# Expert weights spread over the partitions by way of DRAM, with a half-width FIR stage and new orders of the first pass and of attention

## The chip, the cores and the metric

The kernel runs on one core of a Trainium2 chip. The time is the device time of one execution in microseconds (us). Engines are named as in the profile: PE (TensorE matmul; PEld its weight load), DVE (VectorE), ACT (ScalarE), POOL (GpSimd), SP (SyncE, which here only issues DMAs; its queue is SPq). A float32 matmul appears as two PE instructions; the counts in the rows are instructions.

## The reference, cut to what matters

There are B = 16 sequences, each 512 image tokens and 32 text tokens long (L = 544), with C = 256 channels.

```
h   = tokenise(x), txt                                 # 8 projections of 128 x 512 a block
# layer, part 1: normalise, q k v with a 4-tap causal convolution, delta rule over 17 chunks of 32
short, long, wide = fir(v, 3 taps), fir(v, 31), fir(v, 64)
o   = gated mix of short, long, wide, delta, v  -> o @ o_w.T
# layer, part 2: 16-head causal attention with a shared latent key, then the experts
att = softmax(mask(q k^T / 8)) v -> @ Wo
probs = softmax(x @ Wgate + bias); top 2 of 8, normalised -> comb[n, e]
out = shared(x) + sum_e comb[:, e] * (silu(x Wg[e]) * (x Wu[e])) Wd[e]
```

`comb` is the routing weight: one number for each token and expert. In the kernel tokens lie along the free axis, so that number is needed on all 128 partitions.

## The kernel before, in words

Every engine runs a program written out by hand; signals (semaphores with a count for each sequence) are the only order between engines. There are three stages.

**First pass** (lines 800 to 970 for PE; to 2318 us). `body(i, order)` runs once for each of 16 sequences. Its skeleton is the delta rule's 42 groups (`DELTA`): chunk steps of the current tile beside the inversion for the next tile. `placed()` puts the front parts of sequence i+1 into these groups: `turn` (8 transposes of x to channels, L806), `project` (16 matmuls of 512 columns, L817), `mean`, `squares`, `recip`, `qkv`, `conv`, `beta`, `short`, `turned`. Turns stand in groups 0 to 3, projections in 4 to 12, qkv in 21 to 32. The first sequence's front runs alone ahead of body 0; the last body has no front.

**Middle stage: the 31- and 64-tap FIRs** (L986). V holds v for 8 sequences in 9 overlapping windows and all 256 channels; for each channel one matmul multiplies a 128 x 128 Toeplitz block of its taps (TZ, loaded from the DRAM tensor TZD, 16 channels of 1 MB at a time, a ring of four) with its 72 columns. DVE and ACT take turns in copying six channels from PSUM back over V (L1896, L1522). Then SP stores the result (L720 and L722, four DMAs a sequence) and loads the next half (L708 and L710, 640 and 512 KB). There are two such halves, 8 sequences each. SP issues in order: taps, V, the remaining taps, a wait for the last evictions, stores, a wait for all stores.

**Second pass** (from 2702 us), 16 times `attention(i)` and `rest(i, True)`; `rest` also carries the gate and mix of sequence i+1. In `attention`, eight query blocks m are projected (L1119) into PSUM banks 0 and 1 or 2 and 3 in turn, scaled by ACT (L1580), swapped by PE (L1130) and rotated by DVE (L2026 to L2030, `qT`). After all eight come 26 score units: PE scores (L1150), DVE mask and maximum (`top`, L2043, L2050), ACT exp (`soften`, L1603), transposes (L1184) and copies (L2056, L1617), products with the values (L1195) in bank 6, and `heads_out` (L2069), which empties bank 6 and stands two units after a tile's last.

In `rest`, the shared expert's and expert 0's products (`gate_up`, L1264) run while DVE works out `comb` in `gq`. Then PE turns `gq` (L1274), ACT copies it to `cT` (L1643), and PE spreads each expert's row over 128 partitions by a product with a one-hot column of the identity, in two rounds of four experts and one for the last 32 tokens:

```
last = mm(PS[:, 4 + q, :], ident[rows, 32*q+e : 32*q+e+1].to_broadcast([E, P]), cT[rows, 0:512], ...)
```

(L1286, L1291). ACT and DVE copy each from PSUM into `cb` (L1652, L1671, L2130). Only then follow the 18 expert units of the two token halves, shared expert first in each: gate_up(n), ACT silu (L1667), DVE products with up and with `cb` (L2146, L2147), down product (L1327). DVE puts one step of the next sequence's mix (L1971 first) behind each of the units 0 to 8.

## Time and profile before

| | us |
|---|---|
| median of 3 runs | 6512.4 (6507.15 to 6514.8) |
| the profiled execution, own time | 6499.07 |
| its span, first to last instruction | 6497.3 |
| first pass ends, middle stage, second pass starts | 2317.6, to 2711.9 (DVE's first use of F) |
| mean granted TensorE clock | 0.879 |
| PE, DVE, ACT, POOL busy | 5604.7, 3500.0, 2422.2, 1324.2 |

Rows of windows read: start:end and length in us, then busy us and (instructions) of PE, PEld, DVE, ACT and POOL, then PE's granted clock (1.00 is 2.4 GHz, 0.50 is 1.2 GHz), the DMA engines' busy share, and GB/s. Rows of a timeline read: start, length, engine, line, operation, output<-input, shape, count, and in brackets the idle time before it and who ended it. Groups read: line, engine, operation, shapes, count | busy us, mean ns of one | idle time before and its cause. A PE instruction's length is its latency; back-to-back ones overlap, so their pace is the distance of starts.

### The profile page before, as it was taken

The page shows a single profiled execution, that of the slowest core. Times are in us where ns is not written, and L with a number is a line of the kernel's source. Part 1 is how long each engine was busy: PE and PEld are TensorE (multiplying, and loading weights), DVE is VectorE, ACT ScalarE, POOL GpSimd, SP SyncE. Part 2 cuts the span into 40 slices and gives each one's busy share as a digit, 9 for nine tenths or more (in the row PEclk, how much of TensorE's full clock was granted, in tenths as well). Part 3 has the DMA queues.
Part 4 walks back from the last instruction along what each step waited for, and adds up shares of the span by engine and source line. Part 5 has one row for each costly group of instructions (what it writes and reads, how often), then busy time and mean ns, then how long its engine had stood idle before and what let it go on. Part 6 is the DMA issues. An engine that isn't in the chain of part 4 may idle for free.

```text
span 6497.3 us, 95998 instructions
## 1 busy us (share of the span) xinstructions
PE 5604.7 (86%) x38488; PEld 4386.6 (68%) x38488; DVE 3500.0 (54%) x6361; ACT 2422.2 (37%) x6323; POOL 1324.2 (20%) x1031
## 2 busy tenths in 40 slices
PE   3999999999999865369889988988998998898898
PEld 2777877778777765347667666756766665676676
DVE  4445544455544510255665667567566666656654
ACT  2555555555555510022332333233233334323323
POOL 0000000000000000141441343244144324414422
PEclk7999989999889955579999999989989899899998
DMA  2111111111111146400000000000000000000000
GB/s 107 61 41 58 41 45 61 41 58 41 41 61 31 38 152 197 111 21 28 9 20 28 25 8 25 28 8 22 28 25 8 25 25 11 22 28 18 11 28 4
DMA packets 190570, 267.29 MB, mean 41 GB/s; under 512 B 76560, under 2 KB 158736, under 8 KB 185392
## 3 DMA queue, kind: packets, MB, share of 16 engines
q1 hardware_dynamic: 190128, 261.14, 12.4%
q8 instruction: 308, 5.05, 0.3%
q14 instruction: 134, 1.10, 0.1%
HBM read 178.93 MB, written 98.96 MB: 43 GB/s over the span
## 4 chain that ended last, share of the span: by engine, by line
PE 74%; DVE 14%; ACT 5%; issue 3%; SPq 2%; POOL 1%; DMA 1%; POOLq 0%; DVEq 0%; ACTq 0%
PE PS L1264 7%; PE PS L909 4%; PE PS L1150 4%; PE PS L1327 4%; PE PS L1119 4%; PE PS L894 3%; PE PS L986 3%; PE PS L817 3%; DVE arena L2050 3%; PE PS L1184 3%; PE PS L1195 3%; PE PS L942 2%; PE PS L837 2%; PE PS L1034 2%; DVE arena L2056 2%
## 5 line engine op out<-in xcount | busy, mean ns | idle before, releaser
L1603 ACT ACTIVATE arena<-PS,arena 128x256 f32<-128x256 f32 (+4 forms) x1088 | 572.6, 545 | 511.1 <-DVE arena L2050 510.2
L2286 POOL TENSOR_SCALAR arena<-arena 128x100 f32<-128x100 f32 x17 | 8.3, 487 | 2743.3 <-DVE arena L2201 2740.8
L1150 PE MATMUL PS<-arena 64*128 64x256 f32 (+3 forms) x2048 | 420.3, 523 | 116.9 <-ACT arena L1603 68.6
L1861 DVE TENSOR_TENSOR arena<-arena,PS 128x512 f32<-128x512 f32 (+1 forms) x320 | 193.6, 605 | 531.8 <-PE PS L909 530.7
L1184 PEld LDWEIGHTS PS<-cst,arena 128*128 128x128 f32 (+1 forms) x2880 | 325.7, 146 | 199.8 <-issue 147.4
L2050 DVE TENSOR_REDUCE arena<-PS 128x2 f32<-128x1024 f32 (+4 forms) x416 | 443.1, 1065 | 14.4
L1184 PE MATMUL PS<-cst,arena 128*128 128x128 f32 (+1 forms) x2880 | 401.4, 289 | 54.5 <-ACT arena L1603 31.7
L1667 ACT ACTIVATE arena<-PS 128x272 f32<-128x272 f32 x288 | 114.3, 397 | 731.0 <-PE PS L1264 731.0
L2056 DVE COPY arena<-PS 128x512 f32<-128x512 f32 (+1 forms) x544 | 347.0, 681 | 20.5 <-PE PS L1184 17.8
L1264 PE MATMUL PS<-arena,w_wg 128*128 128x272 f32 x1152 | 335.1, 416 | 0.0
L1327 PE MATMUL PS<-arena,w_wd 128*128 128x272 f32 x1152 | 332.1, 415 | 0.5 <-DVE arena L2147 0.5
L1195 PE MATMUL PS<-arena 128*32 128x128 f32 x5760 | 245.1, 289 | 97.1 <-DVE arena L2069 92.3
L2043 DVE TENSOR_TENSOR PS<-PS,cst 128x256 f32<-128x256 f32 (+2 forms) x352 | 193.5, 550 | 248.0 <-PE PS L1150 247.4
L986 PE MATMUL PS<-arena 128*128 128x72 f32 x1024 | 219.0, 406 | 119.7 <-DMA arena<-VD 119.7
L1264 PE MATMUL PS<-arena,w_wu 128*128 128x272 f32 x1152 | 321.0, 402 | 0.0
L909 PE MATMUL PS<-arena 128*128 128x128 f32 (+1 forms) x2560 | 309.5, 265 | 12.2 <-ACT arena L1466 12.2
L894 PE MATMUL PS<-arena 128*128 128x128 f32 (+1 forms) x2560 | 307.0, 264 | 9.7 <-ACT arena L1462 9.7
L1150 PEld LDWEIGHTS PS<-arena 64*128 64x128 f32 x2048 | 176.7, 215 | 201.2 <-ACT arena L1603 92.8
L909 PEld LDWEIGHTS PS<-arena 128*128 128x128 f32 (+1 forms) x2560 | 276.2, 179 | 42.2 <-ACT arena L1466 24.9
L894 PEld LDWEIGHTS PS<-arena 128*128 128x128 f32 (+1 forms) x2560 | 278.4, 178 | 35.3 <-issue 27.4
L986 PEld LDWEIGHTS PS<-arena 128*128 128x128 f32 x1024 | 218.6, 333 | 120.2 <-DMA arena<-VD 120.2
L2270 POOL TENSOR_TENSOR arena<-arena 128x640 f32<-128x640 f32 (+9 forms) x400 | 292.5, 731 | 31.3
(269 smaller groups left out, 12090.5 us busy)
## 6 DMA issues: line engine op xcount, KB each, us to landing
arena<-FT SPq DMA_DIRECT2D x17, 2560.0 KB, 9.2
FT<-arena SPq DMA_DIRECT2D x80, 512.0 KB, 3.8
arena<-x SPq DMA_DIRECT2D x16, 2048.0 KB, 7.6
arena<-TZD SPq DMA_DIRECT2D x32, 1024.0 KB, 4.8
TZD<-WRD SPq DMA_DIRECT2D x128, 128.0 KB, 4.8
arena<-VD SPq DMA_DIRECT2D x16, 640.0 KB, 9.3
arena<-hnD SPq DMA_DIRECT2D x17, 544.0 KB, 3.6
hD<-arena SPq DMA_DIRECT2D x16, 544.0 KB, 3.6
```

What stands on the lines that cost most here:

```text
L894: last = mm(PS[0:n, 4, P * hh:P * hh + n], XT[0:n, hh, 0:n], X[0:n, hh, 0:n], start=True, stop=True)
L909: last = mm(PS[0:n, 6, P * hh:P * hh + n], X[0:n, hh, 0:n], R[0:n, hh, 0:n], start=True, stop=True)
L986: last = mm(PS[:, n % 8, BATCH * NWIN * (c - c0):BATCH * NWIN * (c - c0 + 1)], TZ[:, (half * (C // GROUP) + c // GROUP) % RING, c % GROUP, ...
L1150: last = mm(PS[:, 2 * (n % 2) + e, w * r:w * r + w], qT[rows, m, tok(t)], kz[rows, 0:w], start=True, stop=True)
L1184: last = tr(PS[0:NT[k] if t == 4 else P, bank, P * s:P * s + P], src, ident)
L1195: last = mm(PS[NOPE * s:NOPE * s + NOPE, 6, P * b:P * b + P], vt[0:n_k, k, :], prT[0:n_k, q % 6, P * s:P * s + P], start=k == 0, stop=k == ...
L1264: last = mm(PS[:, bank, 0:HALF], w[:, e, b, :], xn[:, b, cols(a)], start=b == 0, stop=b == KB - 1)
L1327: last = mm(PS[:, 6 + m, 0:HALF], wd[:, e, P * m:P * m + P], gu[:, (n - 1) % 2, :], start=e == MOE[0], stop=e == MOE[-1])
L1603: last = A(dst, src, ACT.Exp, bias=nmax[:, t % 2, at:at + 1], accum_out=rsum[:, t % 2, at:at + 1])
L2050: RED(dst, row, AX.X, ALU.max, negate=True).then_inc(max_done.sem, 1)
L2056: CP(prT[0:n_k, q % 6, :], PS[0:n_k, TURN[q % 3], :]).then_inc(pT_v.sem, 1)
L2270: TT(q3[:, :, 0:w], q3[:, :, 0:w], q3[:, :, w:2 * w], ALU.add).then_inc(st_level.sem, 1)
```

## The change

The one-hot products and their copies go. SP stores `cT` (8 partitions x 544) to a DRAM tensor CD and loads it back, repeated over the 128 partitions, in three DMAs (experts 0 and 1 of the first token half, its other six, all eight of the second half). Each unit waits for the load that brings its weights. With it come three more edits: the FIR stage handles 16 sequences and 128 channels in a half (144 columns a matmul, 256 matmuls in place of 512, V loads and stores of half the width and twice the number, seven of the V loads ahead of the first pass's end, taps once); the first pass's front reaches two sequences ahead; in attention the query blocks come in another order and score unit 0 stands among them.

```diff
+SPREAD = ((0, 0, 2), (0, 2, E), (1, 0, E))
+QORDER = (0, 4, 1, 5, 2, 6, 3, 7)
+def query_bank(n):
+    return 2 * (n % 2) if n < 4 else 2
...
# placed(): project, turn, mean ... of the sequence ahead (2 = two ahead)
+        at = (37, 37, 38, 38, 39, 39, 40, 40, 41, 41, 0, 1, 2, 4, 6, 8)[n]
+        put(pe, at, 2 if at > 8 else 1, "project", n // 8, n % 8)
+    put(pe, 10, 1, "mean")
+        at = [17 + 5 * (2 * n + a) // 4 for a in range(2)]      # qkv
+        put(pe, 34 + k // 3, 2, "turn", k)
-        put(pe, min(k // 2, 3), 1, "turn", k)
-        put(pe, 4 + n * 9 // 16, 1, "project", n // 8, n % 8)
-    put(pe, 14, 1, "mean")
...
# SP, first pass of the last sequence, ahead of the wait for o_done
+                    sp.wait_ge(*conv_done(i, 6))
+                    for early in range(EARLY_V):        # 7
+                        load_v(0, early)
...
# SP, middle stage
+            for s in range(EARLY_V, nseq):
+                load_v(0, s)
+            for n in range(ntaps + RING):
+                load_taps(n)
+            for s in range(nseq):
+                store_lw(0, s)
+            for s in range(nseq):
+                sp.wait_ge(*lw_out[s // 4](1, 0))
+                load_v(1, s)
...
# PE, middle stage
-                        last = mm(PS[:, n % 8, BATCH * NWIN * (c - c0):...], TZ[...], V[:, :, c], ...)
+                        last = mm(PS[:, n % 8, nseq * NWIN * (c - c0):...], TZ[...], V[:, :, c], ...)
...
# SP, second pass
+            def routing(i):
+                sp.wait_ge(*cT_done(i, 1))
+                sp.dma_start(CD, cT[0:E, :]).then_inc(cT_out.sem, 16)
+                sp.wait_ge(*cT_out(i, 16))
+                for q, (a, e0, e1) in enumerate(SPREAD):
+                    sp.dma_start(cb[:, e0:e1, cols(a)], CD...[:, e0:e1, cols(a)].to_broadcast([P, e1 - e0, HALF]))
# refill(j): load_hn, routing(j - 1), load_f
...
# PE, attention
+                            pe.wait_ge(*q_done(i, m - 1 if m < 4 else m))
+                    if m == 5:
+                        pe.wait_ge(*qT_done(i, 4))
+                        scores(i, 0)
# DVE: top(i, 0) behind block 4; ACT: soften(i, 0) behind block 6
-                    if n - 2 in LAST:
-                        heads_out(LAST.index(n - 2))
+                    if n - 1 in LAST:
+                        heads_out(LAST.index(n - 1))
...
# PE, rest
-                if front:
-                    gate_turn(j)
                 pe.wait_ge(*comb_done(i, 1))
                 for t in range(T): tr(... gq ...)
+                if front:
+                    gate_turn(j)
-                for r in range(2):                       # L1286, L1291 and their waits
-                    for q in range(4): mm(...)
# ACT: spread_copies(0), spread_copies(1) and the copy of L1671 go
# DVE: gq written once, not four times (L2123); the four copies of L2130 go; gate_weights follows gate_shift
-                        dve.wait_ge(*cb_act(i, 5))
-                        dve.wait_ge(*cb_dve(i, 4))
+                        dve.wait_ge(*cb_in[...](i, 16))
```

## Rows read from the trace of the kernel before

**Rows 1.** The page, chain that ended last, by engine (SPq is SP's queue).
```profile
PE 74%; DVE 14%; ACT 5%; issue 3%; SPq 2%; POOL 1%; DMA 1%; POOLq 0%; DVEq 0%; ACTq 0%
```

**Rows 2.** Windows of the middle stage: busy us (count), clock, DMA share, GB/s.
```profile
2317.60:2360.40 42.80, 0.01 (x1) 0.01 (x1) 0.00 (x0) 0.00 (x0) 0.00 (x0) 0.50 0.98 332
2360.40:2469.90 109.50, 109.49 (x512) 109.29 (x512) 12.92 (x23) 11.91 (x24) 0.00 (x0) 0.50 0.43 144
2469.90:2546.30 76.40, 0.00 (x0) 0.00 (x0) 0.46 (x1) 0.00 (x0) 0.00 (x0) 0.50 0.92 254
...
2656.00:2711.90 55.90, 0.00 (x0) 0.00 (x0) 4.04 (x8) 0.22 (x2) 0.00 (x0) 0.50 0.86 217
```

**Rows 3.** Timeline of ACT: first instruction of the first body and of the sixteenth.
```profile
151.39 0.40 ACT L1502 ACTIVATE arena<-arena 128x256 f32<-128x256 f32 x1
...
2198.68 0.42 ACT L1502 ACTIVATE arena<-arena 128x256 f32<-128x256 f32 x1 [1.49 <-PE PS L952]
```

**Rows 4.** Windows of one body and of the last (from 2198.7).
```profile
1118.00:1222.00 104.00, 99.74 (x694) 82.35 (x693) 54.84 (x120) 53.48 (x131) 0.00 (x0) 0.98 0.18 58
1222.00:1244.70 22.70, 19.93 (x132) 16.06 (x132) 8.92 (x22) 10.50 (x30) 0.00 (x0) 0.55 0.01 1
2198.70:2317.60 118.90, 100.24 (x750) 86.27 (x750) 40.94 (x108) 50.10 (x132) 0.00 (x0) 0.86 0.10 29
```

**Rows 5.** Windows, the transposes of L806 alone.
```profile
1113.90:1117.90 4.00, 1.54 (x13) 1.46 (x13) 1.00 0.00 0
```

**Rows 6.** The page, group of L986, the middle stage's matmul.
```profile
L986 PE MATMUL PS<-arena 128*128 128x72 f32 x1024 | 219.0, 406 | 119.7 <-DMA arena<-VD 119.7
```

**Rows 7.** Chain in order of time: eight matmul instructions of 272 columns.
```profile
3278.96 1.83 PE PS L1264 x8
```

**Rows 8.** Timeline of SP's queue: eight TZD copies of 128 KB.
```profile
1119.84 9.24 SPq L669 DMA_DIRECT2D TZD<-WRD  x8
```

**Rows 9.** Window over those copies.
```profile
1125.00:1130.00 5.00, 5.00 (x25) 3.18 (x24) 1.39 (x5) 1.53 (x4) 0.00 (x0) 1.00 1.04 263
```

**Rows 10.** Timeline of SP's queue in the middle stage: one store pair.
```profile
2477.59 1.95 SPq L720 DMA_DIRECT2D FT<-arena  x1
2479.57 0.64 SPq L722 DMA_DIRECT2D FT<-arena  x1
```

**Rows 11.** Groups of instructions, 2230 to 2850 us: the evictions.
```profile
L1896 DVE COPY arena<-PS 128x432 f32<-128x432 f32 (+1 forms) x48 | 26.8, 557 | 312.0 <-PE PS L986 312.0
```

**Rows 12.** Timeline of all engines, start of a sequence's scores.
```profile
3332.45 2.08 PE L1150 MATMUL PS<-arena 64*128 64x256 f32 x8 [3.96 <-ACT arena L1603]
```

**Rows 13.** Timelines of DVE and PE, a tile's last copies.
```profile
3115.73 0.70 DVE L2043 TENSOR_TENSOR PS<-PS,cst 128x512 f32<-128x512 f32 x1 [0.80 <-PE PS L1150]
...
3118.21 0.68 DVE L2069 TENSOR_TENSOR arena<-PS,arena 128x512 f32<-128x512 f32 x1
...
3119.03 1.08 PE L1195 MATMUL PS<-arena 128*32 128x128 f32 x16 [2.32 <-DVE arena L2069]
```

**Rows 14.** Timeline of PE around the routing.
```profile
3218.03 0.77 PE L1274 MATMUL PS<-cst,arena 128*128 128x128 f32 x5
...
3229.25 2.18 PE L1327 MATMUL PS<-arena,w_wd 128*128 128x272 f32 x4
3231.22 2.02 PE L1264 MATMUL PS<-arena,w_wg 128*128 128x272 f32 x4
...
3234.83 1.08 PE L1327 MATMUL PS<-arena,w_wd 128*128 128x272 f32 x4
```

**Rows 15.** Timelines of ACT and DVE, same place.
```profile
3220.38 1.28 ACT L1531 ACT_TABLE_LOAD   x1
...
3226.61 3.09 DVE L1971 TENSOR_TENSOR arena<-arena 128x1024 f32<-128x1024 f32 x2
```

**Rows 16.** DMA issues: tensor, queue, count, KB, us to landing.
```profile
arena<-hnD SPq DMA_DIRECT2D x17, 544.0 KB, 3.6
...
out<-arena SPq DMA_DIRECT2D x16, 32.0 KB, 2.8
```

More of the change, by code:

```diff
@@ new lines, in placed @@
+    put(pe, 10, 1, "mean")
+    put(dve, 11, 1, "mean")
+    put(act, 12, 1, "mean")
+    put(pe, 13, 1, "squares")
+    put(act, 13, 1, "squares")
+    for k in range(4):
+        put(dve, 14 + k, 1, "recip", k)
+    put(act, 17, 1, "recip", 3)
+    for n in range(6):
+        at = [17 + 5 * (2 * n + a) // 4 for a in range(2)]
+        for a in range(2):
+            put(pe, at[a], 1, "qkv", n, a)
+            put(act, at[a], 1, "qkv", n, a)
+            for j in (2 * a, 2 * a + 1):
+                put(dve, at[a] + 2, 1, "conv", n, j)
+        put(act, at[1] + 3, 1, "conv", n, CONV - 1)
@@ L157, in placed @@
+    for a in range(2):
+        put(pe, 31 + a, 1, "beta", a)
+    put(act, 33, 1, "beta", 1)
+    put(pe, 34, 1, "bturn")
+    put(act, 34, 1, "bturn")
+    for k in range(9):
+        put(pe, 34 + k // 3, 2, "turn", k)
+        put(act, 34 + k // 3, 2, "turn", k)
     for n in range(2 * FIRS[0]):
-        put(dve, 35 + n, 1, "short", n // 2, n % 2)
+        put(dve, 34 + n, 1, "short", n // 2, n % 2)
     return pe, act, dve
 PLACED = placed()
-FRONT = [[part[1:] for group in engine for part in group if part[0]] for engine in PLACED]
@@ L166, in schedule, with front_parts @@
-def schedule(engine, front):
+def front_parts(engine, ahead):
+    return [part[1:] for group in PLACED[engine] for part in group if part[0] == ahead]
+def schedule(engine, ahead):
     order = []
@@ L170, in schedule @@
         order += [("delta",) + part for part in group]
-        order += [part for part in PLACED[engine][n] if front or not part[0]]
+        order += [part for part in PLACED[engine][n] if part[0] <= ahead]
     return order
@@ L611, in build @@
         groups = []
-        for g0 in range(0, C, GROUP):
+        for g0 in range(0, CW, GROUP):
             for c0 in range(g0, g0 + GROUP, PER_BANK):
@@ L683, in _, with load_taps @@
-            sp.wait_ge(*s_out(nseq, 0))
-            sp.wait_ge(*d_out(nseq, 0))
+            ntaps = CW // GROUP
+            def load_taps(n):
+                if n >= RING:
+                    done = n - RING
+                    last = max(g for g in range(ngroup) if groups[g][0] < GROUP * (done % ntaps + 1))
+                    sp.wait_ge(fir_ps.sem, done // ntaps * ngroup + last + 1)
+                sp.dma_start(TZ[:, n % RING].rearrange("p c m -> p (c m)"),
+                             TZD[:, GROUP * n:GROUP * n + GROUP].rearrange("p c f m -> p (c f m)")).then_inc(tz_in[n % RING].sem, 16)
@@ L742, in _ @@
             load_hb(0)
+            for q in range(2, 4):
+                sp.wait_ge(*lw_out[q](2, 0))
             def refill(j):
@@ L1509, in _ @@
             prepare_a(ACT.Sqrt)
-            for part in FRONT[1]:
-                front(0, *part)
-            for i in range(nseq - 1):
-                body(i, ON_ACT_A)
-            body(nseq - 1, LAST_ACT)
+            for q, ahead in ((0, 2), (0, 1), (1, 2)):
+                for part in front_parts(1, ahead):
+                    front(q, *part)
+            for i in range(nseq):
+                body(i, ORDER[1][min(2, nseq - 1 - i)])
             def window(half, g):
@@ L1882, in body @@
                         front(i + what, *k)
-            for part in FRONT[2]:
-                front(0, *part)
-            for i in range(nseq - 1):
-                body(i, ON_DVE)
-            body(nseq - 1, LAST_DVE)
+            for q, ahead in ((0, 2), (0, 1), (1, 2)):
+                for part in front_parts(2, ahead):
+                    front(q, *part)
+            for i in range(nseq):
+                body(i, ORDER[2][min(2, nseq - 1 - i)])
             def window(half, g):
@@ L2126, in rest @@
                     gate_shift(i, j)
[L2127 to L2132 removed]
+                    gate_weights(i, j)
                 def result_half(a):
```

346 lines of the change are left out of this document (152 added, 194 removed).

## The prediction

> **What bounds the kernel now.** I read the chain first: PE carries 74% of it [rows 1], so removed PE work counts unless a wait takes its place. Then each stage by windows, since each has its own limit. In the middle stage PE works only in two stretches of 109.5 us, at 1.2 GHz, weight loads as busy as matmuls; in the other three (42.8, 76.4 and 55.9 us) it waits for DMA [rows 2]. A first-pass body takes (2198.68 - 151.39) / 15 = 136.5 us [rows 3]: PE nearly always busy, at 0.98 of full clock for 104 us and at 0.55 for the last 22.7. The last body, with no front, still takes 118.9 us, so the front costs only some 18 us [rows 4]. In the second pass the timelines show three places at which PE stands or runs slowly, each touched by the change [rows 12 to 15].
>
> **Middle stage.** (a) Matmuls. 1024 instructions of 72 columns take 219 us, 214 ns each [rows 6]. Eight of 272 columns take 1.83 us at 2.4 GHz, 0.84 ns a column [rows 7]; by that, 72 columns at 1.2 GHz would take 121 ns. So the weight load, 109.29 us busy of 109.50 [rows 2], sets the 214 ns. The change halves the loads: 512 instructions of 144 columns, 121 ns each at 2.4 GHz or 242 ns at 1.2 GHz, that is 62 or 124 us. The trace does not show this shape. I take the high level, because in the bodies PE held 0.98 with wide and narrow matmuls back to back [rows 4], and add 5 us for two cold starts: 219 - 67 = 152 us gained (95 at the low level). Evictions keep their shape of 432 elements: 557 ns on either of two engines [rows 11] against 3 x 2 x 121 = 726 ns of PE for a bank, so they stay hidden; without that cover they would set 557/2 ns a bank, less than PE. Taps, 1 MB for 16 x 2 x 121 ns = 3.9 us, need 270 GB/s of the 332 shown [rows 2], and only once.
>
> (b) First load. Before, 4 MB of taps and 8 x 1152 KB of V, 13.6 MB at 332 GB/s, are the 42.8 us [rows 2]. Seven of sixteen half loads now run under the last body; PE waits for nine (576 KB each) and the first tap block: 6.4 MB, 19 us and 2 of latency. Gained 21 us. If the early ones were not hidden, their 4.1 MB would cost 12 us back.
>
> (c) Stores and loads. A store pair of 544 KB takes 1.95 + 0.64 us of SP's queue, about 2.7 from pair to pair [rows 10]; 16 pairs are the 42 us between evictions and the next loads. The bytes of a half are the same after, in twice the pieces of half the length (512 B). I take the time as set by bytes: eight TZD copies of 128 KB in pieces of 256 B went at 263 GB/s [rows 8, 9]. The wait for all stores becomes a wait by group, and F's load starts before the last store has landed: about one landing of 3 us [rows 16] saved twice, 6 us. The other end: if time goes with pieces, stores cost 2 x 42 us more, the second V load 26, the first 16, in all some 127 us.
>
> The Trainium skill (DMA: Bandwidth & Descriptors, "Measured") gives 138 GB/s for 64 KB and 341 for 1 MB and asks for 1 MiB a DMA. By its fit, an estimate, a V pair of 576 KB would take 5.3 us against 6.6 for one of twice the bytes, so a half's DMAs 1.6 times as long. The 263 GB/s at 128 KB [rows 9] speak against it.
>
> Middle stage: 152 + 21 + 6 = 179 us gained.
>
> **First pass.** Nothing is removed; 32 turns (13 took 1.54 us [rows 5]; 3.8 us) and ten of sixteen projections (20 instructions of 512 columns at 0.84 ns, 8.6 us) go from the crowded first groups to groups 34 to 41, the stretch at 0.55, where matmuls are few and 32 wide [rows 4]. At most, all of what the low clock costs comes back: 22.7 / 2 = 11 us a body. At worst the turns, which now stand directly behind `bturn` and wait for ACT's copy of it, hold up the chunk chain queued behind them on PE; I bound that by 3 us, since the tail's PE stood only 22.7 - 19.9 = 2.8 us in all [rows 4]. I take 5 us for 14 bodies, between the ends, less 12.4 us for turn and projections of sequence 1, now done ahead of body 0 under nothing: 58 us gained (-54 to 142). SP's queue moves load_x(1) ahead of the first stores; later x loads wait for turns already issued, and hide. DVE's recip and conv move with qkv, no closer together than before.
>
> By the Trainium skill (TensorE: Matmul & The Clock Gate, Part 4) transposes do not raise the clock. Here 13 of them, among other matmuls, ran at 1.00 right after the cold stretch [rows 5]. By the rule only the projections would warm the tail, 3 instead of 5 us a body.
>
> **Attention.** Before, scores of units 0 and 1 wait for all eight query blocks, and unit 2 waits 3.96 us for exp of unit 0 [rows 12]. After, mask, maximum and exp of unit 0 run under blocks 4 to 7. That costs: DVE rotates block 5 about 0.6 us later, ACT's copy of block 7 waits behind exp of unit 0 (2.7 us), and blocks 4 to 7 share one bank pair, so each projection waits for the copy before it (0.15 us a block). I follow the engines through and get exp of unit 2 about 2.2 us earlier. `heads_out` one unit earlier: PE waited 2.32 us for it, behind a copy that ends 0.7 us sooner and is needed anyway, while DVE had 0.80 us free ahead [rows 13]; so 0.7 us at three tiles. Sum 4.3 us x 16 = 69 us gained. Ends: all waits gone, (3.96 + 3 x 2.32) x 16 = 175; or DVE and ACT, more loaded under the projections, lose 2 us: -32.
>
> **Routing.** Before: from the turns of gq (3218.03) to the down product of expert 0 (3234.83) 16.8 us [rows 14], filled with one-hot products, copies and, from 3221 on, work at the low clock. After, PE turns gq (done 3218.7), then gate_turn; ACT's copy of cT ends at 3219.6, then exp, table load [rows 15] and silu to 3222.8; down product of the shared expert at 3223.2 instead of 3229.25; gate_up(2) behind it. DVE: unit 0 to 3223.2, mix step 3.09 us, slowed by POOL as before [rows 15], unit 1 from 3226.3. The weights: CD written like a 32 KB store, 2.8 us, one load like hnD's, at most 3.6 [rows 16], with 0.4 of issue: 3226.4. So the transfer is just covered by the mix step; without that cover its 6.8 us would be bare. Expert 0's products end at 3229.2, POOL's work slowing the second one again: 5.6 us before 3234.83. PE stands twice in this stretch and stays at the low clock about as long as now; I take off 1.1 us. 4.5 us x 16 = 72 us gained. Ends: 3231.2 - 3218.8 = 12.4 us (198 us) if all that lies between goes, nothing if the load comes 4.5 us late. On SP's queue `routing` stands behind hb and hn loads, long issued, and ahead of F's load, which waits for DVE 25 us later. The other loads (2.2 MB in all, 7 us at 332 GB/s) are needed later still. The last sequence has no mix to cover them: about 5 us once.
>
> **Sum.** 179 + 58 + 69 + 72 = 378 us off the profiled execution's 6499.07, which lies 13.3 under the median; off the median of 6512.4 it gives 6134 us.
>
> **Rivals.**
> 1. FIR stays at 1.2 GHz: 57 us of the gain go, 6191 us. For it: that clock held through both halves with PE busy throughout [rows 2]. Chance 0.12.
> 2. DMAs go by pieces (or by transfers, as the skill's table has it): 127 us go, 6261 us. Against it rows 9; for it, that the stretch of stores and F's load reaches only 217 GB/s [rows 2]. 0.10.
> 3. The first pass gains nothing or loses 3 us a body: 70 to 112 us go, 6204 to 6246. For it: PE is busy throughout, and its chain is tight. 0.13.
> 4. The routing load is not hidden; DVE waits 4.5 us and more: 6206 us and up. For it: the cover is 0.1 us short even as costed. 0.11.
> 5. Slower: 128 partitions read the same 17 KB, and if that goes at a crawl, DVE waits for it, and PE behind DVE. Without routing the rest gives 306 us, 19 us a sequence; from 23.6 us later than costed the kernel is slower. At 30 us late it takes 6134 + 30 x 16 = 6614 us. No row shows such a read; 0.04.
> The case as summed, 6060 to 6200 us by itself: 0.50.
>
> **Numbers.** 6134 is the likeliest case's. The range 6040 to 6262 holds that case, rivals 1 to 3 and the near part of 4, leaves out some 0.15, and reaches below for first pass or attention near their good ends. 0.2% (13 us) is about what a measurement of this kernel can tell from no change. Faster 0.95, same 0.01, slower 0.04.
>
> **What would show it.** L986: 512 instructions, a clock of 1.00, some 31 us a half; the gap between halves near 73 us; first matmul 21 us after the first pass ends. Bodies of 131 us with a shorter cold stretch. Unit 2's scores and L1195 without their waits of 3.96 and 2.32 us. Down product of expert 0 about 11 us after the turns of gq, and DVE's wait for the load of cb near nothing. The forecast is wrong if L986 stays at 0.50, if V loads double their time, or if DVE waits long for CD's loads.

## The result, and the profile after

The changed kernel takes 6253.4 us (median of 4 runs, 6247.2 to 6286.7; a fifth on record took 6268.6) against 6513.6 for the kernel before in the same measurement (6507.2 to 6515.2). The ratio is 0.9615, 95% interval 0.9585 to 0.9645: 260 us off the median, where 378 us were forecast. The profiled execution is the slowest of the four, 6286.68 us with a span of 6284.9 us and a mean granted clock of 0.920; against the 6499.07 us of before that is 212 us. The stages below are profile against profile.

| stage | before, us | after, us | gained | forecast |
|---|---|---|---|---|
| first pass, to its last PE work | 2317.6 | 2353.5 | -35.9 | 58 |
| middle stage, to DVE's first use of F | 394.3 | 304.3 | 90.0 | 179 |
| second pass | 3785.4 | 3627.1 | 158.3 | 141 |

The chain of the page, by engine: ACT's share rises from 5% to 8% [rows 1].

```profile
PE 70%; DVE 16%; ACT 8%; SPq 2%; issue 2%; POOL 1%; DMA 1%; POOLq 0%; DVEq 0%; ACTq 0%
```

Two starts of body on ACT, the first and the sixteenth [rows 3]; then windows of one long body (306 to 448), of one short body (448 to 583), and of the cold stretch in the long one [rows 4].

```profile
168.29 0.41 ACT L1533 ACTIVATE arena<-arena 128x256 f32<-128x256 f32 x1
...
2236.13 0.42 ACT L1533 ACTIVATE arena<-arena 128x256 f32<-128x256 f32 x1 [1.49 <-PE PS L996]
```

```profile
306.00:448.00 142.00, 131.25 (x900) 106.02 (x901) 69.00 (x154) 74.61 (x179) 0.00 (x0) 0.92 0.15 47
448.00:583.00 135.00, 125.22 (x900) 102.30 (x900) 68.96 (x154) 74.28 (x179) 0.00 (x0) 0.97 0.16 49
412.00:436.00 24.00, 21.83 (x126) 15.87 (x126) 4.66 (x11) 11.86 (x29) 0.00 (x0) 0.51 0.00 1
```

The first body starts at 168.3 and not at 151.4. The fifteen bodies take (2236.13 - 168.29) / 15 = 137.9 us where they took 136.5. They come in two kinds: 135 us at a clock of 0.97, and some 142 us at 0.92, with a stretch at 0.51.

The middle stage, windows of the first load, of each half's matmuls and of the gap between them [rows 2], and the group of the matmul [rows 6].

```profile
2353.50:2378.80 25.30, 0.00 (x0) 0.02 (x1) 0.41 (x1) 0.00 (x0) 0.00 (x0) 0.50 1.05 293
2378.80:2442.10 63.30, 63.28 (x256) 53.23 (x256) 14.04 (x23) 14.46 (x24) 0.00 (x0) 0.98 0.44 158
2442.10:2530.30 88.20, 0.00 (x0) 0.00 (x0) 0.40 (x1) 0.13 (x1) 0.00 (x0) 0.51 0.91 220
...
2593.50:2657.80 64.30, 0.28 (x2) 0.00 (x0) 4.09 (x8) 1.89 (x3) 0.00 (x0) 0.53 0.77 193
```

```profile
L1030 PE MATMUL PS<-arena 128*128 128x144 f32 x512 | 126.6, 424 | 113.7 <-DMA arena<-VD 88.4 <-DMA arena<-TZD 25.3
```

The clock is 0.98 and 0.96, as forecast, and weight loads are no longer busy throughout (53.23 of 63.28 us). But each matmul instruction still takes 63.28 / 256 = 247 ns (246 from start to start once they run), where 121 were forecast. The loss is in the matmul itself. The first load is 25.3 us where it was 42.8; the gap is 88.2 us, longer than the 76.4 of before.

SP's queue in that gap, one store pair [rows 10].

```profile
2468.70 0.91 SPq L679 DMA_DIRECT2D FT<-arena  x1
2469.65 0.64 SPq L681 DMA_DIRECT2D FT<-arena  x1
```

A store pair, with half the bytes, comes every 1.63 us, against 2.7 before: 32 pairs are 52 us, where 16 pairs took 42. The V loads behind them take 35.7 us for 30.3, and the wait of 3.5 us for the last store to land is gone. These three make the 11.8 us by which the gap grew.

The routing in the second pass, timelines of PE, DVE and POOL in the same place as [rows 14, 15]. L1321 turns `gq`, L1358 is a down product (shared expert, expert 0, expert 1), L1109 the turn of the mix.

```profile
3152.13 0.83 PE L1321 MATMUL PS<-cst,arena 128*128 128x128 f32 x5
...
3158.15 2.18 PE L1358 MATMUL PS<-arena,w_wd 128*128 128x272 f32 x4 [4.50 <-DVE arena L2166]
...
3163.89 1.18 PE L1358 MATMUL PS<-arena,w_wd 128*128 128x272 f32 x4
...
3168.98 1.19 PE L1358 MATMUL PS<-arena,w_wd 128*128 128x272 f32 x4 [2.08 <-DVE arena L2164]
...
3190.24 1.09 PE L1109 MATMUL PS<-cst,arena 128*128 128x128 f32 x8
```

```profile
3158.01 4.46 DVE L1991 TENSOR_TENSOR arena<-arena 128x1024 f32<-128x1024 f32 x2
...
3163.76 4.22 DVE L1991 TENSOR_TENSOR arena<-arena 128x1024 f32<-128x1024 f32 x2
```

```profile
3157.40 6.13 POOL L2349 TENSOR_TENSOR arena<-arena 128x1024 f32<-128x1024 f32 x4 [21.31 <-DVE arena L1977]
3163.61 4.09 POOL L2353 TENSOR_TENSOR arena<-arena 128x1024 f32<-128x1024 f32 x2
```

Expert 0's down product stands 3163.89 - 3152.13 = 11.8 us behind the turns of `gq`, as forecast (11.2; before 16.8). But the turn of the mix stands 38.1 us behind them, where it stood 39.0. The 5.0 us won at expert 0 shrink to 2.7 at expert 1 and to 1.2 at expert 2 (3173.24 by the same view; before, 3237.58 and 3240.33). Expert 1 waits 2.08 us for DVE, and behind that wait the gate_up from 3170.01 to 3173.24 takes 3.2 us where it takes 1.8 later. The slow gate_up from 3160.12 to 3163.89 is not new: it took 3.6 us before [rows 14]. The DVE mix steps take 4.46 and 4.22 us. Before they took 3.09 [rows 15] and 2.07, with a product of 2.31 us between them that takes 0.44 elsewhere. They run beside POOL's 10.2 us of work. The loads of `cb` are no part of it: the first takes 4.0 us to land (row of DMA issues: KB, us to landing) and is there some 3 us before DVE needs it. Only in the last sequence, where no mix stands in between, did DVE wait for it, 3.4 us once.

```profile
arena<-CD SPq DMA_DIRECT2D x16, 272.0 KB, 4.0
```

### The profile page after: what moved, and what is told of

It reads as the page before. It is cut to its first block, busy times and chain, and to the rows that moved or that the text cites. A ratio compares the mean times of both kernels' runs of the same rounds, so it can differ in the third digit from the quotient of the medians.

```text
span 6284.9 us, 93725 instructions
## 1 busy us (share of the span) xinstructions
PE 5371.3 (85%) x37464; PEld 4133.7 (66%) x37464; DVE 3488.6 (56%) x6249; ACT 2428.9 (39%) x6273; POOL 1338.0 (21%) x1031
## 4 chain that ended last, share of the span: by engine, by line
PE 70%; DVE 16%; ACT 8%; SPq 2%; issue 2%; POOL 1%; DMA 1%; POOLq 0%; DVEq 0%; ACTq 0%
PE PS L1313 7%; PE PS L953 4%; PE PS L1358 4%; PE PS L1231 4%; PE PS L861 4%; PE PS L1148 3%; PE PS L938 3%; DVE arena L2053 3%; PE PS L1242 3%; PE PS L881 3%; PE PS L986 2%; PE PS L1185 2%; ACT arena L1619 2%; PE PS L1078 2%; PE PS L1030 2%
## 5 line engine op out<-in xcount | busy, mean ns | idle before, releaser
L1148 PE MATMUL PS<-arena 64*128 64x256 f32 (+3 forms) x2048 | 386.3, 485 | 100.1 <-ACT arena L1619 77.2
L1358 PE MATMUL PS<-arena,w_wd 128*128 128x272 f32 x1152 | 339.2, 421 | 107.4 <-DVE arena L2166 70.5
L1358 PEld LDWEIGHTS PS<-arena,w_wd 128*128 128x128 f32 x1152 | 221.2, 200 | 172.5 <-DVE arena L2166 74.8
L1148 PEld LDWEIGHTS PS<-arena 64*128 64x128 f32 x2048 | 162.1, 197 | 180.7 <-ACT arena L1619 105.8
L2308 POOL TENSOR_TENSOR arena<-arena 128x100 f32<-128x100 f32 x17 | 278.0, 16352 | 2.8 <-POOL arena L2305 0.4
L1313 PEld LDWEIGHTS PS<-arena,w_wg 128*128 128x128 f32 x1152 | 234.9, 205 | 61.4 <-issue 9.1
L1313 PEld LDWEIGHTS PS<-arena,w_wu 128*128 128x128 f32 x1152 | 235.0, 204 | 54.2
```

What stands on the lines that cost most here:

```text
L1148: last = mm(PS[:, 2 * (n % 2) + e, w * r:w * r + w], qT[rows, m, tok(t)], kz[rows, 0:w], start=True, stop=True)
L1313: last = mm(PS[:, bank, 0:HALF], w[:, e, b, :], xn[:, b, cols(a)], start=b == 0, stop=b == KB - 1)
L1358: last = mm(PS[:, 6 + m, 0:HALF], wd[:, e, P * m:P * m + P], gu[:, (n - 1) % 2, :], start=e == MOE[0], stop=e == MOE[-1])
L2308: TT(st4[:, :, 1, :], ms.rearrange("p (g h) -> p g h", h=GH), powers[:, 0:1].to_broadcast([P, 100]).rearrange("p (g h) -> p g h", h=GH), A ...
```

## The experiments

Times are medians; where a ratio is given it is to the runs of the kernel before on the same chip, with its 95% interval. "Att0" is PE's first matmul of the second pass's first attention.

### The four parts by themselves

Each kernel is the one before with the lines of one part of the diff: `routing()` and what goes with it; `QORDER`, the early `scores(i, 0)` and `heads_out`; `placed()`; `CW`, `PER_BANK` and the FIR's DMAs.

> The kernel before with the routing weights sent through DRAM and nothing else of the change. The forecast's own term: 4.5 us a sequence, 72 us in all (ratio 0.989). Theory from the profile after: turns of gq to the turn of the mix shrink by only 0.3 us a sequence, so 5 us (0.999), because the nine DVE mix steps, slowed by POOL, set the end of that stretch. Rival: the 3.9 us a sequence that the profile after shows between the output projection and the turns of gq (clock) also belong to this part; then about 67 us (0.990), but found there and not behind the turns of gq.

> The kernel before with only the new order of the attention (query blocks, score unit 0 among them, heads_out one unit earlier). The forecast's own term: 4.3 us a sequence, 69 us (0.989). Theory from the profile after: 6.3 us a sequence, 100 us (0.985), and with the 3.9 us up to the turns of gq, if these belong to this part, 160 us (0.975).

> The kernel before with only the first pass's new order. The forecast's own term: 58 us gained (0.991). Theory from the profile after: the first pass ends 36 us later (1.0055), since PE waits in every body for ACT's sigmoid and for DVE, which takes back what the clock gives. Rival: the loss of the profile after came from the other parts (the seven V loads, or one execution's disturbance); then it is within 13 us of no change, or faster.

> The kernel before with only the half-width FIR stage. The forecast's own term: 179 us (0.9725). Theory from the profile after: 90 us (0.986): 512 matmul instructions at 246 ns a piece though the clock is high, first load 17 us shorter, the stretches of stores and loads 20 us longer. Rival: the rate of the matmuls hangs on the state in which the first pass leaves the chip; then the pace differs from 246 ns here.

| part alone | us | ratio | gained | forecast |
|---|---|---|---|---|
| routing | 6436.7 | 0.9896 (0.9882 to 0.9909) | 70 | 72 |
| attention | 6335.0 | 0.9736 (0.9723 to 0.9749) | 172 | 69 |
| first pass | 6544.0 | 1.0057 (1.0045 to 1.0070) | -37 | 58 |
| FIR | 6414.9 | 0.9861 (0.9847 to 0.9874) | 92 | 179 |

The parts sum to 298 us, the whole gives 260. First pass and FIR by themselves do what they do in the whole: the first pass ends 33 us later, the FIR has the same 126.6 us of matmuls. The second pass does not add. PE's timeline, cut at the first matmul of each stretch, mean of 15 sequences in us (mix: turn of the mix; next: next attention):

| kernel | attention to scores | to output projection | to turns of gq | to mix | to next | total |
|---|---|---|---|---|---|---|
| before | 31.1 | 87.8 | 35.7 | 38.4 | 37.1 | 230.1 |
| routing alone | 31.0 | 87.3 | 34.3 | 37.7 | 36.8 | 227.1 |
| attention alone | 21.5 | 91.0 | 32.0 | 38.0 | 36.7 | 219.2 |
| all four | 22.1 | 90.6 | 32.6 | 38.1 | 37.0 | 220.3 |

Attention alone has all that the four have together. Its two edits (score unit 0 among the query blocks, `heads_out` one unit earlier) were not run apart; the waits tell them apart. Its gain stands in two places. First, in the waits of PE over the second pass (us in total, times, longest), of before and then of attention alone:

```profile
PE PS L1195 <- DVE arena L2069: 92.3, 48, 2.3
PE PS L1150 <- ACT arena L1603: 68.6, 16, 4.6
```

```profile
PE PS L1112 <- ACT arena L1601: 77.3, 16, 4.8
```

The 92.3 us for DVE's copies of `heads_out` are gone; the wait of unit 2 for ACT's exp is no shorter (68.6, now 77.3). The first scores' wait for the rotations falls from 46.1 us to 20.9, by the same view. So most of this first place is `heads_out`: 5.8 us a sequence, against 1.6 for the first scores. Second, in the windows from the output projection to the turns of `gq` and from there to the mix (same sequence, the eighth; before, then attention alone, then routing alone):

```profile
4558.83:4593.59 34.76, 34.76 (x172) 26.00 (x173) 8.88 (x26) 8.04 (x13) 1.17 (x1) 0.90 0.10 33
4593.59:4632.62 39.03, 35.30 (x147) 27.06 (x145) 30.08 (x49) 8.67 (x21) 12.89 (x7) 0.83 0.20 72
```

```profile
4491.95:4523.50 31.55, 31.55 (x173) 24.32 (x174) 8.90 (x26) 8.05 (x13) 1.17 (x1) 1.00 0.13 36
4523.50:4561.36 37.86, 34.13 (x147) 26.32 (x145) 30.05 (x49) 8.69 (x21) 12.89 (x7) 0.86 0.20 74
```

```profile
4547.21:4581.46 34.25, 34.25 (x167) 25.51 (x168) 8.57 (x23) 8.04 (x13) 1.17 (x1) 0.90 0.11 33
4581.46:4619.52 38.06, 30.95 (x120) 23.89 (x118) 29.77 (x45) 6.20 (x16) 13.76 (x7) 0.87 0.38 133
```

In the first of the two windows PE is busy throughout with the same work, 172 and 173 instructions; with the new attention ahead of it the clock there is 1.00 for 0.90, which is 3.2 us. The routing alone takes 4.35 us of PE's work out of the second window (35.30 to 30.95) and gets 0.97 us: PE's waits take the rest.

### Leaving one part out

> The whole change without its new first-pass order. Theory (that order by itself lost 37 us, and its part of the kernel shares nothing with the others but the state at the end of the first pass): 6253 - 37 = 6216 us (0.955). Rival: with the seven early V loads under the last body the new order is needed to cover them; then it takes 6240 us or more.

> The whole change without the way of the routing weights through DRAM: one-hot products and copies as before. If the parts add, 6253 + 70 = 6323 us. Theory: they don't. Attention alone already has a sequence of 219.2 us, the whole change 220.3, since the stretch from the turns of gq to the turn of the mix is set by PE's two waits for DVE and the clock behind them, and the stretch ahead of it already runs at a high clock; so 6235 to 6253 us, 0.957 to 0.960, as fast as the whole or faster.

> Only the half-width FIR and the attention order, so neither the routing by DMA nor the new first pass. Theory (behind the new attention the routing's way is worth nothing: 3491.5 us with it against 3491.8 without, from the first attention to the end): 6245 us, the same as with the routing (0.959). Rival, the parts add by their single ratios: 6513 - 172 - 92 = 6249, and with routing 6179, which the 6245 measured with routing already speaks against; or the 14 us by which the kernel without routing lay above the whole show here too: 6259.

Without the first pass: 6245.3 us, 0.9591 (0.9577 to 0.9604), so the first pass costs 8 us in the whole, not 37, by the medians; by the profiles it ends at 2319.7 for 2353.5, 34 us earlier. The profiled execution of the whole is 33 us above its own median; whether its other executions, which were not traced, end the first pass as late is not shown. The rival's reason, that the new order is needed to cover the early V loads, fell: the first matmul of the FIR comes 25.2 us behind the first pass's end without that order and 25.3 with it. Without the routing: 6267.0 us, 0.9623 (0.9610 to 0.9636). FIR and attention alone: 6241.2 us, 0.9586 (0.9573 to 0.9599), against 6245.3 with the routing. So behind the new attention the routing is worth 14 us one time and costs 4 the other. Both are within what the runs of such kernels scatter. In the second pair the time from att0 to PE's last work is 3489.0 us without and 3491.5 with it. A sequence settles at 218.5 us without it; with it some sequences go at 218.5 and others in the threes of the whole change (217.7, 219.2, 221.9).

### FIR: what sets the 247 ns

> The whole change without the new first-pass order, and in the FIR stage each matmul's moving operand is 144 contiguous columns of the tap block in place of a channel's 144 columns of V, 512 bytes apart; this leaves out the true FIR product. Theory (a strided moving operand is read at half rate): a pace of 121 to 150 ns in place of 246, 51 to 64 us less in the two stretches of matmuls. Rival (weight load or clock set the pace): 246 ns as before, no gain.

> The whole change without the new first-pass order; in the FIR stage the moving operand is 144 columns of a tap block at a stride of 1, 2, 3, 4, 6, 8, 12 and 14 elements for the eight tap blocks of each half; this leaves out the true FIR product. Theory (any stride halves the rate): the 16 channels of the first block take some 32 x 134 ns = 4.3 us, all others 32 x 246 ns = 7.9 us. Rival (the stride of exactly 128 elements is the bad one): all blocks 4.3 us, or the time rises with the stride.

```diff
-  TZ[..., c % GROUP, :], V[:, :, c],
+  TZ[..., c % GROUP, :], TZ[:, r].rearrange("p c m -> p (c m)")[:, 126 * (c % GROUP):... + 144],   # contiguous
+  TZ[..., c % GROUP, :], TZ[:, r].rearrange("p c m -> p (c m)")[:, 0:S[c // GROUP] * 144:S[c // GROUP]],   # strides
```

The group of the matmul with contiguous columns:

```profile
L1024 PE MATMUL PS<-arena 128*128 128x144 f32 x512 | 69.0, 300 | 114.3 <-DMA arena<-VD 88.1 <-DMA arena<-TZD 26.2
```

69.0 us in place of 126.7. The kernel takes 6172 us (0.948), 73 less than the kernel without the new first pass, from which alone it differs: by the profiles some 58 in these matmuls and 17 from att0 on (3474.5 us for 3491.5), where nothing was touched.

A row that counts the instructions touching a window counts too many, since their latencies overlap. The pace is the distance of the starts: last start less first, divided by the count less one. So, at the high clock and then at the low one, first contiguous columns, then the channels of V in the whole change (shortest, median and longest latency in ns; first and last start in us; shape and count):

```profile
L1024 PE MATMUL PS<-arena x182: 283/285/286, 2356.8 to 2379.0; 128*128 128x144 f32 x182
L1024 PE MATMUL PS<-arena x21: 447/447/448, 2347.8 to 2352.6; 128*128 128x144 f32 x21
```

```profile
L1030 PE MATMUL PS<-arena x238: 421/423/425, 2382.6 to 2440.9; 128*128 128x144 f32 x119
L1030 PE MATMUL PS<-arena x16: 420/422/426, 2531.4 to 2535.0; 128*128 128x144 f32 x16
```

Contiguous columns pass at 122.5 ns an instruction at 2.4 GHz and 240 at 1.2 GHz. Those of V, 128 elements apart, pass at 246 and some 244. So for this operand the higher clock gives nothing, and at the low clock the stride costs nothing. The weight loads are the same in both kernels, so they do not set the 246 ns.

Then the kernel with strides (run once), at strides 2, 3 and 4, inside the blocks of 32 instructions of the first half:

```profile
L1025 PE MATMUL PS<-arena x30: 287/288/288, 2351.0 to 2354.6; 128*128 128x144 f32 x30
L1025 PE MATMUL PS<-arena x30: 362/362/363, 2354.9 to 2360.6; 128*128 128x144 f32 x30
L1025 PE MATMUL PS<-arena x30: 433/434/434, 2361.2 to 2368.6; 128*128 128x144 f32 x30
```

| stride, float32 elements | 1 | 2 | 3 | 4 | 6 | 8 | 12 | 14 | 128 (V) |
|---|---|---|---|---|---|---|---|---|---|
| ns an instruction, high clock | 122.5 | 127 | 193 | 256 | 253 | 260 | 253 | 248 | 246 |

Stride 1 is from the kernel with contiguous columns, 128 from the whole change.

So a stride is nearly free up to 8 bytes, costs 1.6 times at 12 and doubles the time from 16 bytes on, with no further rise up to 512. "Any stride halves" was wrong, since stride 2 does not; "the stride of 128 elements alone" was wrong too. Four columns touch one, two, three and four lines of 16 bytes at strides 1, 2, 3 and 4. The paces fit an estimate of two columns' time a line, and at least one a column: 2, 3 and 4 lines give 1, 1.5 and 2 times 122.5 ns. The Trainium skill (SBUF — State Buffer, Door 1: The DMA port swizzle) speaks of lines of 16 bytes of which at least two elements must be hit for full bandwidth. That is two float32 of four, and by that rule the trace agrees: stride 2 is all but free, stride 4 is not. Where the same note lets float32 stride for free up to 4, the 256 ns at stride 4 decide against it. In this case the rule of two hits would have told in advance that V[:, :, c] is slow at the high clock.

### FIR: what sets the stores

> The whole change without the new first-pass order, and in the FIR stage the stores of the last 32 tokens go as one DMA for four sequences instead of one each, the same bytes and pieces: 48 fewer DMAs in the two stretches. Theory (the stores are paced by the queue that issues them, 0.68 us for each small one): 48 x 0.68 = 33 us less, 6212 us (0.954), the gap between the halves 72 us in place of 88. Rival (bytes and pieces pace them, the DMA engines being busy 0.77 of the time): within 10 us of 6245.

```diff
-  sp.dma_start(dst[LI:L], src[0:LT, NWIN - 1, :])...
+  if s % 4 == 3:
+      sp.dma_start(FT[s - 3:s + 1, LI:L, 1 + f, cw].rearrange("s p c -> p s c"),
+                   V[WIN * f:WIN * f + LT, NWIN * (s - 3) + NWIN - 1:NWIN * s + NWIN:NWIN, :])...
```

6220.0 us, 0.9554 (0.9541 to 0.9567): 25 us less. SP's queue, then the window of the whole gap:

```profile
2419.10 7.52 SPq L673 DMA_DIRECT2D FT<-arena  x7
```

```profile
2408.50:2485.50 77.00, 0.02 (x1) 0.00 (x0) 0.40 (x1) 0.15 (x1) 0.00 (x0) 0.51 0.99 252
```

The gap is 77.0 us for 88.6, and the same is saved again at the end. The seven large stores now come every 1.07 us where they came every 0.95 between small ones, and the DMA engines are busy 0.99 of the gap (0.90 with the small stores). So the queue did set the pace, and 25 of the 33 us are had before the engines set it. The V loads are another matter: 35.7 us in all after the change, 30.3 before, for the same bytes in twice the DMAs, 1.18 times as long. By the fit of the Trainium skill (DMA: Bandwidth & Descriptors, Anatomy of one DMA) the prediction had an estimate of 1.6 times; no run here shows so much.

### First pass: where the clock's gain goes

> The whole change with, in the first pass, beta's turn two groups later (36 for 34), the nine turns of the sequence after next in groups 36 and 37 for 34 to 36, and the first two projections one group later. Theory (PE's waits for ACT's sigmoid, 38 us over the first pass, are what the new order loses): these waits go, and the first pass ends 15 to 35 us earlier, 6220 to 6240 us. Rival (the body is set by the delta chain and by DVE, and a wait removed comes back behind it): the first pass ends within 8 us of where it did, 6245 to 6260 us.

> The whole change with one part of the first pass moved on ACT: the preparation of the table for silu stands in group 19 in place of 17, behind the square root of tile 4 in group 18 instead of ahead of it. Theory (the new order puts a square root between the preparation and the silus, so two more table loads of 1.28 us a body, 28 in 14 bodies, 36 us): 42 table loads in 14 bodies, the first pass ends at 2310 to 2325 us in place of 2353.5, 6217 us (0.955). Rival (ACT's loads are covered, and the order of PE's work loses the time): the end of the first pass stays within 8 us, 6245 to 6260 us.

```diff
-    put(pe, 34, 1, "bturn")                      # and ACT
+    put(pe, 36, 1, "bturn")
-    put(pe, 34 + k // 3, 2, "turn", k)
+    put(pe, 36 + k // 5, 2, "turn", k)
-    put(act, 17, 1, "recip", 3)                  # the other kernel: prepares the silu table
+    put(act, 19, 1, "recip", 3)
```

Beta's turn later: 6265.7 us (6260 to 6289), 0.9638 (0.9620 to 0.9655), and the first pass ends at 2352.9. PE's waits in the first pass, of the whole change and then of this kernel (L894 is beta's turn, waiting for ACT's sigmoid; L948 a chunk step of the delta rule):

```profile
PE PS L894 <- ACT arena L1448: 31.0, 14, 2.2
PE PS L948 <- ACT arena L1497: 25.5, 57, 0.8
```

```profile
PE PS L948 <- ACT arena L1497: 71.8, 84, 2.5
```

The 31.0 us at L894 are gone and 46.3 have come at L948. The bodies are now all alike, 138.2 us, with the same mean. The rival held: a wait removed came back behind it.

ACT's table loads over 14 bodies (groups of ACT's instructions), of before, of the whole change, and of the kernel with the preparation moved:

```profile
L1496 ACT ACT_TABLE_LOAD x28 | 35.9, 1283 | 0.5
...
L1417 ACT ACT_TABLE_LOAD x14 | 18.0, 1283 | 0.3
```

```profile
L1527 ACT ACT_TABLE_LOAD x28 | 35.9, 1283 | 0.3
...
L1482 ACT ACT_TABLE_LOAD x14 | 18.0, 1283 | 0.2
L1445 ACT ACT_TABLE_LOAD x14 | 18.0, 1283 | 0.2
L1448 ACT ACT_TABLE_LOAD x14 | 18.0, 1283 | 0.2
```

```profile
L1527 ACT ACT_TABLE_LOAD x28 | 35.9, 1283 | 0.5
...
L1448 ACT ACT_TABLE_LOAD x14 | 18.0, 1283 | 0.3
```

The new order has 70 loads of 1.28 us where there were 42, since a square root now falls between the preparation for silu and the silus. Moving the preparation brings them back to 42 and takes 36 us off ACT's busy time, and the first pass ends no earlier but later, at 2361.0 us; the kernel takes 6281.2 us, 0.9645 (0.9631 to 0.9659). This theory fell. The 36 us that matched the loss so well were covered work.

What the traces do show is the chain of one body, its pieces summed by engine from one body's start to the next:

| body | PE | ACT | DVE | clock |
|---|---|---|---|---|
| before, 288.6 to 424.4 | 115.5 | 8.1 | 8.9 | 0.91 |
| after, short, 448 to 583 | 110.7 | 13.4 | 8.3 | 0.97 |
| after, long, 306 to 448 | 115.5 | 11.2 | 12.6 | 0.92 |

The better clock takes 4.8 us off PE's part, as forecast (5), and ACT's part grows by 5.3 us. In the long bodies a cold stretch costs the 4.8 again and DVE's part grows by 3.7. Which step of the order would have to move is open; two were tried and neither was it.

### Routing: what takes back PE's gain

> The whole change without the new first-pass order, and POOL's weighting of the third and fourth filter outputs only for the last 32 tokens; this leaves out the weighting of the other 512. Theory (POOL beside DVE stretches DVE's first two mix steps from 1.5 to 4.4 us, expert 1's products come late for it, and PE then runs at the low clock): both steps take 1.5 us, the stretch from the turns of gq to the turn of the mix falls from 38.1 us to 33 to 35, 45 to 75 us in all. Rival: the stretch is set by PE's first wait, for the shared expert's product, and by the clock behind it; then 37 us or more.

> The same as the kernel with the table preparation moved, and the FIR's stores of the last 32 tokens as one DMA for four sequences. If the two act in different stages they add: 25 us less than the first alone, 6192 us (0.951) if that one comes to 6217. Rival: the clock's phase at the start of the second pass takes back up to 25 us.

> The kernel with both mends, but with the one-hot products and copies in place of the routing's way through DRAM. Theory (behind the new attention the routing's way is worth nothing): within 13 us of the kernel with both mends and the routing. Rival (the parts add): 70 us slower than that one, 6262 us.

> The kernel with both mends and the routing; POOL's weighting of the third and fourth filter outputs goes to ACT, eight pieces of 64 columns behind each of the units 1 to 5, and DVE adds both; nothing is left out. Theory (POOL beside DVE holds back what the routing frees): DVE's first two mix steps fall from 4.4 to 1.5 us, the stretch from the turns of gq to the turn of the mix from 38.1 to 34 to 36 us, 30 to 60 us less than the kernel with both mends. Rival: 40 small pieces keep ACT some 11 us busy and its silus come late, and DVE has one more addition, so nothing or a loss.

```diff
# x_pool: POOL's mix
-                for ts, n in TILES:
+                for ts, n in TILES[1:]:
# t_actmix: ACT, behind silu of units 1 to 5, eight each; mix(j) of POOL goes
+                    last = A(f1, f1, ACT.Copy, scale=gw[0:m, 20 * t + 5 * hh + k:... + 1])     # 64 columns
# t_actmix: DVE, step 5 of the mix, one more addition
+                        last = TT(o[0:n, ts, :], o[0:n, ts, :], F[0:n, ts, 4, :], ALU.add)
```

With POOL's work cut to 32 tokens: 6183.2 us (0.9495), 62 less than the kernel it differs from, and from the turns of `gq` to the mix 33.6 us for 38.0. DVE's first two mix steps there take:

```profile
3112.57 2.52 DVE L1985 TENSOR_TENSOR arena<-arena 128x1024 f32<-128x1024 f32 x2
...
3115.96 1.54 DVE L1985 TENSOR_TENSOR arena<-arena 128x1024 f32<-128x1024 f32 x2
```

PE no longer waits for expert 1's product. So POOL's work held the stretch back. The two mends together (table, stores) take 6272.9 us, 0.9630 (0.9615 to 0.9644), 8 us less than with the table alone: att0 comes 28 us earlier, but from there the same instructions take 3497 us where they took 3477. With one-hot products in place of the routing: 6269.7 us, 0.9624 (0.9605 to 0.9642), again no difference. With the weighting on ACT: 6227.4 us, 0.9571 (0.9539 to 0.9602), and 35.5 us from the turns to the mix. By the medians that is 45 us less than the kernel with the two mends; but two of its runs took 6207 to 6208 us and two 6247 to 6248, so the gain lies between some 25 and 65.

### The version that beats both, and the routing's worth

> The whole change, but the first pass as before; the FIR's stores of the last 32 tokens as one DMA for four sequences, and the weighting of the third and fourth filter outputs on ACT. Sum of the runs so far: 6245 without the new first pass, 25 us less by the stores, 45 us less by ACT (219.2 to 216.0 us a sequence), so 6175 us (0.948), the first pass ending at 2320 us.

> The same with one-hot products and copies in place of the routing's way through DRAM. Theory (with POOL's mix work gone DVE no longer takes back what the routing frees on PE; PE's busy time between the turns of gq and the turn of the mix is 34.2 us with one-hot products and was 29.4 us in the last run): the stretch takes 37 to 38 us with one-hot products against 35.5, so 25 to 45 us slower than the kernel above. Rival (the clock's steps even both out at the same period, as they did at 218.5 us a sequence): within 13 us.

The whole change, the first pass as before, the merged small stores, the weighting on ACT: 6171.0 us (three runs of 6162 to 6171, two of 6200), 0.9495 (0.9472 to 0.9518), 82 us less than the change as made. Its DVE and PE at the routing:

```profile
4385.07 1.54 DVE L2004 TENSOR_TENSOR arena<-arena 128x1024 f32<-128x1024 f32 x2
```

```profile
4385.21 2.18 PE L1355 MATMUL PS<-arena,w_wd 128*128 128x272 f32 x4 [4.50 <-DVE arena L2182]
...
4390.58 1.08 PE L1355 MATMUL PS<-arena,w_wd 128*128 128x272 f32 x4
```

The mix steps take 1.54 us, and of PE's two waits here only the first, 4.50 us for the shared expert's product, is left; one of 1.0 us comes some 20 us later. A steady sequence takes 215.0 us.

The same with one-hot products takes 6261.9 us, 0.9616 (0.9603 to 0.9629). The stretch from the turns to the mix, first through DRAM, then with one-hot products:

```profile
4379.18:4414.65 35.47, 29.33 (x119) 23.06 (x118) 25.31 (x47) 16.14 (x56) 3.53 (x1) 0.90 0.41 143
```

```profile
4422.13:4461.85 39.72, 34.40 (x148) 26.25 (x146) 27.76 (x51) 18.61 (x61) 3.53 (x1) 0.87 0.19 71
```

So in this kernel the routing is worth 91 us by the medians. But that is not the routing alone, since moving the weighting to ACT costs time with one-hot products: with the copies and the weighting both on ACT the stretch is 39.7 us, longer than with POOL's weighting (37.9). The fair rival is the best kernel with one-hot products. The best that was measured, FIR and attention alone at 6241 us, lacks the merged stores, which are worth 25 us; with them it would take some 6216 us, an estimate. Against that the routing and the weighting on ACT are together worth some 45 us, and the routing gains them only with an edit that the change does not have.

## Why the prediction was right and wrong

**Middle stage, 179 forecast, 90 measured.** (a) Matmuls: 152 forecast, 219.2 - 126.5 = 92.7 measured. The clock, the halved weight loads and the cover of the evictions were right. The step that failed is "512 instructions of 144 columns, 121 ns each at 2.4 GHz". The 0.84 ns a column behind it came from [rows 7], whose columns are contiguous, and for such columns it holds (122.5 ns for 144). But the FIR reads a channel's columns 512 bytes apart, and at that stride a column takes 1.71 ns at 2.4 GHz, no less than at 1.2. The step ahead of it, 121 ns for 72 columns at 1.2 GHz, is not refuted: by the pace of V's columns at that clock, 244 ns for 144, it would be 122, so before the change the weight load of 214 ns hid it. Rival 1 gives nearly the measured pace, 242 ns, by another mechanism, since the clock did rise; it only brought nothing here. (b) First load: 21 forecast, 17.5 measured. (c) Stores and loads: 6 forecast, -20.2 measured (-11.8 between the halves, -8.4 behind). "I take the time as set by bytes" failed for the stores, which the queue paces (52 us for 42), and for the V loads (35.7 for 30.3); what paces those no run separates. Rival 2 had the sign but not the size (-127).

**First pass, 58 forecast, -36 in the profile, -37 alone.** The clock in the tail did come back: 4.8 us of PE's chain against 5 us a body. What failed is the step that takes these 5 us as gained for 14 bodies, with nothing else becoming late: a body takes 1.4 us more, since ACT's part of the chain grew by as much as PE's fell, and about every second body has a cold stretch of its own. The 17 us of the longer prologue are near the 12.4 forecast. This is rival 3.

**Attention, 69 forecast, 172 alone.** Both terms were mis-sized, one each way. Unit 2's wait for exp, from which 2.2 us were to go, stayed (68.6 us in all, then 77.3); what went is part of the first scores' wait for the rotations, 1.6 us a sequence (46.1 to 20.9 in all), since unit 0 now stands inside the query blocks. `heads_out` was costed at 0.7 us for each of three tiles and took away all of it, 92.3 / 48 = 1.9 us each, 5.8 a sequence for 2.1. And 3.2 to 3.7 us a sequence come from work that is not touched, the output projection and gate, which now runs at 1.00 of the clock (0.90 before). That gain stood in no term.

**Routing, 72 forecast, 70 alone, nothing in the whole.** Expert 0's product and the load's cover are as forecast. The step that failed is that the 4.5 us won at expert 0 are taken as won for the sequence: the term stopped there. The next unit's mix step, slowed by POOL to 4.2 us, was late next, and the stretch to the mix shrank by 0.3 us in the profile. Of the 70 us alone, 49 stand in the profile. Of its 3.0 us a sequence 1.4 lie between output projection and turns of `gq`, where the gate's turns were moved away and the clock is a little better (0.90 for 0.88), and only 0.7 in the stretch behind; the new attention has that clock already. Rivals 4 and 5 did not happen. So the 70 us alone meet the forecast of 72 by luck: most of them lie where it did not look.

**Sum.** 378 - 89 (middle) - 94 (first pass) + 17 (second pass) = 212, the difference of the profiles. The median gains 48 more: 33 since this execution was the slowest, 15 since that of before lies below its median. The second pass of kernels that don't differ in it took 3474.5 to 3500.3 us from att0, by how the low-clock stretches fall; that is as much as most of these 33.

## What to carry to other kernels

Before a matmul is made wider or its clock is to rise, look at how its moving operand lies: a pace taken from contiguous columns is not that of strided ones, and here the strided ones gained nothing from the higher clock. Redo such a pace from the distance of starts, not from counts in a window. When work leaves one engine, follow the gain on to the next point at which the engines meet, here the turn of the mix nine units later; it is kept only if nothing late stands in between. And when parts of a change each shorten the same low-clock stretch, their single gains don't add.

## What the runs showed of the hardware

- TensorE's pace by the stride of a float32 moving operand, 144 columns, high clock: 122.5 ns at stride 1, 127 at 2, 193 at 3, 248 to 260 at 4 to 14, 246 at 128 elements. At the low clock it is 240 at stride 1 and some 244 at 128.
- A DVE operation in two pieces (128 x 1024 and 32 x 256 float32), with two inputs in SBUF, takes 1.54 us alone and 4.2 to 4.5 us beside POOL's product of the same kind. The Trainium skill (SBUF — State Buffer, Who interferes with whom) names such a pair of instructions as the one that contends; the trace agrees.
- A store costs SP's queue 0.68 us at 16 KB and 0.95 at 256 KB, from start to start; where the DMA engines are busy 0.99 of the time, one of 256 KB takes 1.07.
- ACT.Copy of 64 columns with a scale for each partition takes 339 ns in the mean; 600 of them, overlapping, keep ACT busy for 151 us.
- The clock falls into a pattern that repeats with the sequences: mostly 228.2 and 232.6 us in turn before, 217.7, 219.2 and 221.9 in threes after, 218.5 in several other kernels, 215.0 in the best.
